# A transformer block with routed experts: the choice of experts in two halves, casts spread over the steps, and the last group routed ahead of the first blocks

### Which function is being tuned?

```python
def attn(x):                                   # x: 16 sequences x 256 tokens x 128
    q, k, v = split(layernorm(x) @ W_attn + b_attn)         # 16 heads of 8
    q, k = elu(q) + 1, elu(k) + 1
    kv, ksum = running sums over the tokens of k v^T and k
    return (q . kv) / (q . ksum + 1e-6) @ W_proj + b_proj
def ffn(x):                                    # 8 experts, 128 -> 512 -> 128
    route = softmax(x @ Wr + br); best two experts of each token, weights made to sum to 1
    return sum over the two of weight * (relu(x @ W1[e] + b1[e]) @ W2[e] + b2[e])
x = x + attn(layernorm(x)) ; x = x + ffn(layernorm(x))
```

### What does the change do?

The function that chooses is cut in two: `choose_first` (bias, best expert) at the end of step s, `choose_second` (second expert, sums) in step s + 1 between multiplication and reduction, with positions behind the quotient and ranks behind the second prefix. ScalarE's casts of the weights, formerly in pairs behind each step, are single items, three ahead of the turned output's copy and three behind. GpSimd's products, subtractions of low parts and scatters are assigned to other steps. Behind the last step the logits, choice and ranks of the last group stand ahead of the blocks, and its positions and table come earlier among them. The diff:

```diff
--- before.py
+++ after.py
@@ -62,16 +62,16 @@
     N1 = (TOP * T1 * P - E * (SLOTS - 1) + SLOTS - 1) // SLOTS
     N2 = NBLK - N1
     assert N1 >= 12 and FIRST == NG - 2
-    SPREAD = 7
+    SPREAD = 6
     part_of = [0 if t < T1 else 1 for t in range(NT)]
 
     SCATTERS = 2 * NT
-    CASTS = {1: 3, 2: 3, 3: 2, 4: 2, 5: 2, 6: 2, 7: 2}
-    LOWS = {2: 3, 3: 3, 4: 2, 5: 2, 6: 2, 7: 2, 8: 2}
-    KV_AT = {0: 6, 1: 7, **{s: s + 4 for s in range(4, 12)}}
+    CASTS = {**{s: (3, 3) for s in range(2, 7)}, 7: (2, 0)}
+    LOWS = {3: 3, 4: 3, 5: 3, 6: 3, 7: 3, 8: 1}
+    KV_AT = {0: 6, 2: 7, **{s: s + 3 for s in range(5, 13)}}
     KV_BEFORE = 6
-    X_AT = {7: 2, 8: 3, 9: 4, 10: 3, 11: 4, 12: 6, 13: 6, 14: 6, 15: 6}
-    assert sum(CASTS.values()) == sum(LOWS.values()) == 2 * E
+    X_AT = {7: 1, 8: 2, 9: 3, 10: 3, 11: 4, 12: 4, 13: 7, 14: 7, 15: 9}
+    assert sum(a + b for a, b in CASTS.values()) == 2 * sum(LOWS.values()) == 4 * E
...
@@ -526,7 +526,7 @@
                 pool.wait_ge(step_done, s)
                 if s in KV_AT:
                     kv_products(KV_AT[s])
-                if s == 2:
+                if s == 1:
                     add_bproj(2)
                 if s == 3:
                     add_bproj(3)
@@ -603,19 +603,19 @@
                     nc.scalar.activation(b1T[:, :], ps[:, 6, 0:E * HC], ACT.Copy).then_inc(b1T_out, 1)
 
 
-            def cast_weights(n):
-
+            def cast_weights(k):
+
+                n, scaled = k // 2, k % 2
                 e = n % E
                 act.wait_ge(scale_done, 1)
                 if n < E:
-                    w1e = wf[:, 0, e * HID:(e + 1) * HID]
-                    nc.scalar.activation(w1h[:, e], w1e, ACT.Copy, scale=sc[:, 12:13]).then_inc(wcast_done, 1)
-                    nc.scalar.activation(w1e, w1e, ACT.Copy, scale=sc[:, 12:13]).then_inc(wcast_done, 1)
+                    raw, high = wf[:, 0, e * HID:(e + 1) * HID], w1h[:, e]
+                    scale = sc[:, 12:13]
                 else:
-                    ec = slice(e * HC, (e + 1) * HC)
                     act.wait_ge(pfx_done, (5 + e // (E // 2)) * TPU)
-                    nc.scalar.activation(w2p[:, ec, 0], wf2[:, ec], ACT.Copy, scale=sc[:, 13:14]).then_inc(wcast_done, 1)
-                    nc.scalar.activation(wf2[:, ec], wf2[:, ec], ACT.Copy, scale=sc[:, 13:14]).then_inc(wcast_done, 1)
+                    raw, high = wf2[:, e * HC:(e + 1) * HC], w2p[:, e * HC:(e + 1) * HC, 0]
+                    scale = sc[:, 13:14]
+                nc.scalar.activation(raw if scaled else high, raw, ACT.Copy, scale=scale).then_inc(wcast_done, 1)
 
             def denominator(u):
 
@@ -682,6 +682,9 @@
                 denominator(s)
                 if s - 3 in ended_by:
                     copy_logits(ended_by[s - 3])
+                between, behind = CASTS.get(s, (0, 0))
+                for n in range(cast, cast + between):
+                    cast_weights(n)
                 copy_yT(s)
                 if s >= 1:
                     statistics(s - 1)
@@ -691,9 +694,9 @@
                     nc.scalar.activation(b1s[:], b1T[:], ACT.Copy, scale=sc[:, 17:18]).then_inc(b1s_done, 1)
                 if s >= 2:
                     norm_2(s - 2)
-                for n in range(cast, cast + CASTS.get(s, 0)):
+                for n in range(cast + between, cast + between + behind):
                     cast_weights(n)
-                cast += CASTS.get(s, 0)
+                cast += between + behind
...
@@ -728,21 +731,19 @@
             statistics(U - 1)
             copy_x2T(U - 3)
             norm_2(U - 2)
+            copy_x2T(U - 2)
+            norm_2(U - 1)
             copy_turned(0)
             copy_turned(1)
+            copy_x2T(U - 1)
             hidden(0)
-            copy_x2T(U - 2)
+            copy_logits(NG - 1)
             copy_turned(2)
-            norm_2(U - 1)
             hidden(1)
             copy_turned(3)
             for n in range(NBLK):
                 if n + 2 < NBLK:
                     hidden(n + 2)
-                if n == 0:
-                    copy_x2T(U - 1)
-                if n == 1:
-                    copy_logits(NG - 1)
                 copy_y(n)
                 if n + 4 < NBLK:
                     copy_turned(n + 4)
@@ -923,26 +924,31 @@
                 nc.vector.tensor_tensor(tiles(rows_h, u)[:, :, D:2 * D], xs[:, u % 4], tiles(rows_h, u)[:, :, 0:D],
                                         ALU.subtract).then_inc(xl_done, 1)
 
-            def choose(g):
-                gt = tiles_of(g)
+            def top(g, values, best, where, onehot):
+
                 n = group_tiles(g)
                 over_e = lambda a: a.unsqueeze(2).broadcast_to([P, n, E])
                 iota_t = iota8[:, :].unsqueeze(1).broadcast_to([P, n, E])
                 scratch = r8[:, 0, 0:n, :]
-
-                def top(values, best, where, onehot):
-                    link(nc.vector.tensor_reduce(best, values, AX.X, ALU.max))
-                    link(nc.vector.tensor_tensor(scratch, values, over_e(best), ALU.is_equal))
-                    link(nc.vector.tensor_tensor(r8[:, 2, 0:n, :], iota_t, scratch, ALU.mult))
-                    link(nc.vector.tensor_reduce(where, r8[:, 2, 0:n, :], AX.X, ALU.min))
-                    link(nc.vector.tensor_tensor(onehot, iota_t, over_e(where), ALU.is_equal))
-
+                link(nc.vector.tensor_reduce(best, values, AX.X, ALU.max))
+                link(nc.vector.tensor_tensor(scratch, values, over_e(best), ALU.is_equal))
+                link(nc.vector.tensor_tensor(r8[:, 2, 0:n, :], iota_t, scratch, ALU.mult))
+                link(nc.vector.tensor_reduce(where, r8[:, 2, 0:n, :], AX.X, ALU.min))
+                link(nc.vector.tensor_tensor(onehot, iota_t, over_e(where), ALU.is_equal))
+
+            def choose_first(g):
+                gt = tiles_of(g)
                 dve.wait_ge(lg_out, g + 1)
-                link(nc.vector.tensor_tensor(lg[:, gt, :], lg[:, gt, :], br_s[:, :].unsqueeze(1).broadcast_to([P, n, E]), ALU.add))
-                top(lg[:, gt, :], r1[:, 0, gt], rows[:, gt, D + 1], hot[:, 0, gt, :])
-                link(nc.vector.scalar_tensor_tensor(out=r8[:, 1, 0:n, :], in0=hot[:, 0, gt, :], scalar=-3.4e38, in1=lg[:, gt, :],
+                link(nc.vector.tensor_tensor(lg[:, gt, :], lg[:, gt, :],
+                                             br_s[:, :].unsqueeze(1).broadcast_to([P, group_tiles(g), E]), ALU.add))
+                top(g, lg[:, gt, :], r1[:, 0, gt], rows[:, gt, D + 1], hot[:, 0, gt, :])
+
+            def choose_second(g):
+                gt = tiles_of(g)
+                others = r8[:, 1, 0:group_tiles(g), :]
+                link(nc.vector.scalar_tensor_tensor(out=others, in0=hot[:, 0, gt, :], scalar=-3.4e38, in1=lg[:, gt, :],
                                                     op0=ALU.mult, op1=ALU.add))
-                top(r8[:, 1, 0:n, :], r1[:, 1, gt], r1[:, 6, gt], hot[:, 1, gt, :])
+                top(g, others, r1[:, 1, gt], r1[:, 6, gt], hot[:, 1, gt, :])
                 mine = slots_of(g)
                 link(nc.vector.tensor_tensor(picked[:, mine.start + 1:mine.stop, :], hot[:, 0, gt, :], hot[:, 1, gt, :], ALU.add))
                 with nc.allow_low_precision(reason="counts of at most 32 tiles, exact in fp16"):
@@ -1054,18 +1060,20 @@
                 multiply(s, 1)
                 if s == 1:
                     maxima_over_partitions()
+                if s - 4 in ended_by:
+                    choose_second(ended_by[s - 4])
                 reduce(s, 0)
                 if s == 1:
                     dve.wait_ge(wall_done, 1)
                     link(nc.vector.tensor_copy(sc[:, 4:7], ps[:, 6, T + P:T + P + 3]))
                 reduce(s, 1)
+                if s == U - 1:
+                    table_copies(0)
+                quotient(s)
                 if s - 4 in ended_by:
                     positions(ended_by[s - 4])
                 if s == U - 3:
                     counts(0)
-                if s == U - 1:
-                    table_copies(0)
-                quotient(s)
                 if s >= 2:
                     shift_2(s - 2)
                 if s >= 3:
@@ -1075,7 +1083,7 @@
                 if s == 2:
                     bias_scales()
                 if s - 3 in ended_by:
-                    choose(ended_by[s - 3])
+                    choose_first(ended_by[s - 3])
                 if s == U - 3:
                     table_full(0)
                     table_ends(0)
@@ -1089,10 +1097,12 @@
                 dve.sem_inc(step_done, 1)
 
 
+            choose_second(FIRST)
             positions(FIRST)
             shift_2(U - 2)
+            split_low(U - 3)
             shift_2(U - 1)
-            split_low(U - 3)
+            split_low(U - 2)
 
             def gates():
                 nc.vector.tensor_tensor(r1[:, 3, :], r1[:, 1, :], r1[:, 0, :], ALU.subtract).then_inc(gap_done, 1)
@@ -1128,6 +1138,9 @@
```

(47 more changed lines are left out.)

### Where does the old version spend its time?

The page is one execution under the profiler, slowest core; times in us unless marked ns, Lnnn a source line. Parts: engine busy times, 40 slices in busy tenths (PEclk is TensorE's granted clock), DMA queues, the critical chain, the costliest instruction groups (busy, mean ns, idle before and its releaser), DMA issues.

```text
span 420.0 us, 8384 instructions
## 1 busy us (share of the span) xinstructions
PE 330.0 (79%) x2473; PEld 257.0 (61%) x2473; DVE 298.5 (71%) x605; ACT 217.0 (52%) x628; POOL 258.9 (62%) x254
## 2 busy tenths in 40 slices
PE   4899995989698769979665872299999999998300
PEld 4778773667476547647444751198888888887300
DVE  6789989767966787688922783088777777777267
ACT  2787116576557413523552730177666666665053
POOL 4749998398669887764766147455555555555500
PEclk9899997999899969969756886589999999999855
DMA  8960000000000000110142111114222222211188
GB/s 229 341 182 0 2 0 0 4 0 1 2 0 13 25 29 20 53 44 20 53 125 74 39 52 51 37 34 116 79 71 78 79 77 79 64 39 40 39 344 256
DMA packets 23958, 29.26 MB, mean 70 GB/s; under 512 B 3806, under 2 KB 18569, under 8 KB 23916
## 3 DMA queue, kind: packets, MB, share of 16 engines
q1 hardware_dynamic: 18934, 19.02, 15.0%
q0 software_dynamic: 4544, 9.38, 7.0%
q10 hardware_dynamic: 438, 0.33, 0.4%
HBM read 16.04 MB, written 12.67 MB: 68 GB/s over the span
## 4 chain that ended last, share of the span: by engine, by line
PE 45%; issue 16%; POOL 13%; DVE 13%; ACT 4%; DMA 3%; another core or an unknown queue 2%; SPq 1%; POOLq 0%; ACTq 0%; DVEq 0%
PE ps L1236 10%; POOL y_rows L549 6%; PE ps L1235 4%; PE ps L1401 4%; PE ps L1400 3%; PE ps L1381 3%; POOL x_rows L512 3%; PE ps L1405 3%; PE ps L1383 3%; PE ps L1382 3%; PE ps L1207 2%; POOL wraw L483 2%; DMA qk<-y_rows 2%; DVE work L896 2%
## 5 line engine op out<-in xcount | busy, mean ns | idle before, releaser
L549 POOL DMA_INDIRECT y_rows<-kvt,yid x78 | 74.7, 958 | 70.3 <-ACT kvt L725 57.5
L1114 DVE CAST wraw<-ps 128x1024 f16<-128x1024 f32 x39 | 47.7, 1224 | 57.2 <-ACT ps L718 27.2
L512 POOL DMA_INDIRECT x_rows<-rows,pos_i x64 | 63.4, 990 | 26.5 <-issue 18.1
L718 ACT ACTIVATE ps<-ps,b1s 128x256 f32<-128x256 f32 x156 | 60.1, 449 | 25.4 <-PE ps L1383 13.0
L1400 PE MATMUL ps<-w,wraw 128*128 x312 | 54.5, 229 | 0.1
L1401 PE MATMUL ps<-w,wraw 128*128 x312 | 52.5, 229 | 0.1
L1381 PE MATMUL ps<-wraw,w1h 128*128 128x256 f16 x156 | 45.3, 290 | 7.2 <-ACT wraw L703 4.0
L1236 PE MATMUL ps<-kvt,tri 128*128 128x384 f32 (+1 forms) x96 | 38.3, 514 | 14.3 <-DVE work L896 14.3
L1118 DVE TENSOR_TENSOR wraw<-ps,wraw 128x1024 f16<-128x1024 f32 x39 | 47.7, 1224 | 1.3
L1383 PE MATMUL ps<-wraw,w1l 128*128 128x256 f16 x156 | 45.2, 290 | 0.0
L1382 PE MATMUL ps<-wraw,w1h 128*128 128x256 f16 x156 | 45.1, 289 | 0.0
(11 more groups left out here) (230 smaller groups left out, 775.8 us busy)
## 6 DMA issues: line engine op xcount, KB each, us to landing
wraw<-x_rows SPq DMA_DIRECT2D x39, 130.0 KB
qk<-y_rows SPq DMA_DIRECT2D x8, 512.0 KB, 6.8
wraw<-in_L_ffn_W_dram SPq DMA_DIRECT2D x1, 2048.0 KB, 11.6
out_dram<-x SPq DMA_DIRECT2D x8, 256.0 KB, 4.5
x<-in_L_attn_x_dram SPq DMA_DIRECT2D x3, 512.0 KB, 7.7
y_rows<-kvt,yid POOLq DMA_INDIRECT x78
x_rows<-empty SPq DMA_DIRECT2D x9, 130.0 KB, 2.6
x_rows<-rows,pos_i POOLq DMA_INDIRECT x64
```

What stands on the lines that cost most here:

```text
L512: nc.gpsimd.indirect_dma_start(out=x_rows, out_offset=bass.IndirectOffsetOnAxis(ap=pos_i[:, c, t:t + 1], axis=0), in_=rows[:, t, :], in_of ...
L549: nc.gpsimd.indirect_dma_start(out=y_rows, in_=ysb[:, n % YG, g], in_offset=None, out_offset=bass.IndirectOffsetOnAxis(ap=yid[:, n, g:g + ...
L718: ins = nc.scalar.activation(o, o, ACT.Relu, bias=b1s[:, bass.ds(e * HC + c, 1)])
L1114: nc.vector.tensor_copy(hh[:, n % 2], inner(n)).then_inc(hi_done, 1)
```

### How long did it take before?

| | |
|---|---|
| median of runs | 422.03 us |
| profiled execution | 421.8 us, its span 420.0 us |
| granted TensorE clock, mean | 0.877 of full speed |
| busy, share of the span | TensorE 79%, VectorE 71%, GpSimd 62%, ScalarE 52% |
| chain of waits | TensorE 45%, issue 16%, GpSimd 13%, VectorE 13% |
| TensorE busy, 260 to 280 us | 10.01 of 20 us |
| TensorE busy, 280 to 380 us | 99.94 of 100 us |

### What was predicted before the run?

It took VectorE's place on the chain in the attention steps, and GpSimd's scatters before the first block loads, as the limits. Terms -2 - 3 + 2 - 2 gave about -5 us: 417 us, range 407 to 426.

### Faster or slower?

Change in run time: +2.7%.

The changed kernel takes 434.37 us (median of 10 runs, 433.06 to 440.11) against 423.7 us for the kernel before, measured beside it: ratio 1.0271, 95% interval 1.0234 to 1.0309. It is slower by 2.7%. The executions of one program fall into faster and slower ones (the changed kernel's near 433.7 and near 438 us), and the ratios, taken over more executions than the medians, leave out the slowest.

A forecast was written before the change was run, and what follows sets the result against it.

The forecast's parts named there:

- scatters in the last steps: Fourteenth and fifteenth steps: four more GpSimd scatters stand behind the same start, at 1.26 us each, costing 5.0 us.
- the first load: Loading of the first block behind the steps: said to move by about -7 + 5 us, entering the sum as -2.
- Casts: ScalarE casts moved into the hole before the turned output: perhaps 3 us more gained in the attention steps.
- The choice in halves: Attention steps: three expert choices split, each worth at most half of 3.3 us, so up to 5 us gained.
- The order behind the steps: Behind the last step: last group's choice ahead of block 0 -3, block 0 waiting +2, earlier scatters -2 us.
- The last group's choice ahead of the blocks: Moved ahead of block 0, where VectorE was idle: removes about 3 us of work from the blocks.
- the earlier scatters: Last group's scatters, behind the steps: begin some 8 us earlier, of which a part, -2 us, was counted.
- the later block 0: First block behind the steps: waits about 2 us longer because the last group's choice goes ahead of it.
- The stall: Unexplained 6.39 us stall at 251.27 us, while GpSimd scatters without a pause: expected to remain in another place.

### Why was the prediction wrong?

The prediction said 417 us (407 to 426), and the kernel takes 434.37 us, 2.7% more than before.

**The main cause.** GpSimd's tensor operations held VectorE's small operations. In the changed kernel GpSimd's products of k and v mostly begin when VectorE's signal announces a step's end, with its last operations still to run, and its products and subtractions of weights also fall on the second half of the choice. VectorE's operations with two inputs in SBUF then stood until GpSimd's were over: a shift of 0.16 us lasted 5.39 us, low parts 2.37 instead of 0.42 us, parts of the choice 0.84 to 1.67 us instead of 0.21 us. VectorE was busy 17.5 us longer for the same instructions, and the quotient of step 15 came at 215.42 us instead of 206.48 us, although that of step 5 had come 5.7 us earlier. With waits added so that from step 8 on the products start behind those operations, and nothing taken away, all shifts were back at 0.153 to 0.180 us, the quotient came at 207.07 us, and the kernel took 428.51 us: the waits gave back 5.9 us of the 10.7 us lost. The Trainium skill, in "SBUF — State Buffer", section "SBUF: two separate sides", calls the port pair that VectorE and GpSimd share an exclusive lock, wanted by VectorE operations with two SBUF inputs too when the GpSimd operation reads SBUF, and says that the loser blocks fully. The trace agrees: the reduction between the held operations (one SBUF input) took 0.20 us at 105.28 us, and the 5.39 us end with GpSimd's run of instructions.

**The second cause**, scatters in the last steps, was seen, but set against a gain that did not come. The prediction said that four scatters more would stand in the last two steps, 5.0 us, and took them against 7 us which the first load would gain, so the first load would come 2 us earlier. (The scatters it read from 193.50 us on begin at 194.41 us, behind an operation of 0.72 us; the sum does not rest on this.) In the traces it came 15.4 us later: TensorE turned the first block at 214.52 us before, 8.0 us after the quotient of step 15, and at 229.92 us in the changed kernel, 14.5 us after it. From that quotient to block 6 it took 73.9 us instead of 67.2 us. With the scatters of before in the changed kernel the stretch took 68.4 us and the kernel 426.92 us, where part of the gain is from holds that went too. What the scatters cost by themselves is not shown: with the added waits and three scatters moved from step 15 to steps 13 and 14 the kernel took 427.29 us against 428.51 us.

**Casts: a gain in the early steps.** The prediction had 3 us from casts moved into ScalarE's idle time. The quotient of step 5 came 5.7 us earlier, and VectorE's waits for the denominators fell from 15.2 to 9.9 us. None of this is from the choice, whose first half runs only behind that quotient, and with the choice put back undivided the quotient of step 5 was as early (96.33 us). No run splits the gain between the casts and GpSimd's changed order in these steps.

**The choice in halves: wrong.** The prediction had up to 5 us from three split choices. From the quotient of step 5 to that of step 6, with the first second half between them, the time rose from 11.6 to 15.0 us; the holds on four operations of that half are 3.6 us. Around the second one, from step 9 to 10, it stayed (14.5 and 14.6 us). For steps 12 to 14, with the third, it rose from 24.3 to 26.6 us, where VectorE waits 2.57 us (1.22 us before) for ranks that now come behind the second prefix.

**The order behind the steps: wrong.** The last group's choice ahead of the blocks was counted as -3, the earlier scatters as -2, the later block 0 as +2. Put into the kernel before alone, it gave 423.01 against 423.57 us, nothing clear of noise. The stretch before block 6 did not become shorter with that work taken out of the blocks (68.3 us against 67.2 us), and the last group's scatters began 1.6 us earlier instead of 8, since they stand in GpSimd's queue behind the first block's results, for which it waited 13.82 us. In the changed kernel they began at 259.29 us, 13 us later than before.

**The stall: right.** A stall that no dependency explains was expected to remain elsewhere. It did: TensorE stands for 6.70 us until 267.29 us, and between 269 and 279 us it is idle for 0.5 to 1.9 us between the last products of one block, as it was for 0.4 to 2.5 us between 260 and 272 us before. Both times GpSimd scatters without a pause for most of it. Its cause was not tried.

```profile
267.29 0.39 PE L1402 MATMUL ps<-b2p,ones_b 128*128 x1 [6.70 <-ACT kvt L728]
...
270.98 0.27 PE L1415 MATMUL ps<-w,wraw 128*128 x1 [1.31 <-issue]
273.07 0.27 PE L1415 MATMUL ps<-w,wraw 128*128 x1 [1.83 <-issue]
275.20 0.27 PE L1415 MATMUL ps<-w,wraw 128*128 x1 [1.86 <-issue]
```

**The step that failed.** Every VectorE operation entered the sum with its duration before (3.3 us for a choice, of which half was to be gained three times), wherever the change put it and whatever GpSimd did then. So a gain of 7 us was carried to the end of the steps, where the runs show a quotient 8.9 us later, and 0.6 us later once the products wait. The trace of before showed the risk only by absence: seven of its sixteen shifts waited for GpSimd's own result just ahead of them, and the products began later in the step, so the two engines took turns. Moving the products one sequence later in the kernel before alone did not bring the holds about (423.83 us, one shift of 1.83 us); there the products of the later steps stood behind scatters and began 2.2 to 5.3 us after the shifts. In the changed kernel GpSimd has finished its scatters when the signal comes, or just then, and with one scatter more in each of steps 7 to 9 two of its holds were gone.

**What stays open.** With the added waits and three scatters taken out of step 15 the kernel still takes 427.29 us, 4 us above before. Holds in step 6 (parts of the choice up to 1.69 us, a low part of 2.37 us) and the ranks behind the second prefix in step 13 are left in that kernel; how much each costs was not measured alone. With the waits alone the trace loses 3.5 us against before from the quotient of step 5 to that of step 6, 4.1 us from step 12 to 15 and 6.9 us from there to block 6, and gains 5.0 us up to step 5 and 1.9 us from step 6 to 12. The waits together with the scatters of before were not run.

### What carries over to other kernels?

Before small VectorE operations with two SBUF inputs are moved, or GpSimd's tensor work is moved to start on VectorE's signal, lay the two engines side by side: such an operation can cost what is left of GpSimd's run (5.39 us here), not its own duration (0.16 us). The profile counts the hold as busy time, so look for single instructions that became longer, not for idle time. A signal sent from VectorE's queue behind its last operation, without a wait for that operation, lets GpSimd start in front of it (113.61 against 113.65 us); let GpSimd wait for a later, harmless point, such as the next multiplication from PSUM. And see what stands ahead of moved work in its engine's queue: the last group's scatters could not start earlier than the first block's results in front of them.

### What was not expected of the hardware?

The hold outlasts one instruction: the shift recorded as starting at 123.42 us, 0.04 us ahead of the product, ended only at 128.81 us, behind three GpSimd instructions in a row (products 4.22 us, subtraction 1.15 us), while the low part at 113.65 us was let through after 2.37 us, between two products of about 2.2 us each. So the operation that the profile records first is not always the one that goes through. Multiplications that read PSUM and one SBUF tensor kept their 1.3 us beside running products (two took 2.62 us from 101.03 us, with the products running from 100.96 us).
